# Prologue of a gated delta-rule decoder layer: identity fill and high parts of x on ScalarE, identity matrix loaded first

## What was changed

The fill of Zn moves from one GpSimd copy to four ScalarE copies, one for each sequence, as jobs "U" at slots 2, 6, 10 and 15. The copies that make xh_ move from VectorE to ScalarE and from slots 16 to 19 to slot 0; GpSimd's subtractions for xl_ are all at slot 16. The identity matrix is loaded ahead of x, and the other constants in two pieces behind it; TensorE waits for the identity and x before the transposes and for the other constants behind them.

```diff
-    "SX": [("high", "dve", 0), ("low", "pool", 0)],
+    "U": [("fill", "act", 0)],
+    "SX": [("high", "act", 0), ("low", "pool", 16)],
...
-FIRST = SX_JOBS + C_JOBS + [("A", 0, 0), ...] + N_JOBS + PREPARE[0]
-FIRST_SLOTS = [16, 17, 18, 19, 0, 2, 4, 6, 8, 10, 12, 14, 1, 3, 4, 5, 7, 16, 21,
-               19, 24, 20, 22, 20]
+FIRST = SX_JOBS + C_JOBS + [("A", 0, 0), ...] + N_JOBS + PREPARE[0] + [("U", b, 0) for b in range(B)]
+FIRST_SLOTS = [0, 0, 0, 0, 0, 2, 4, 6, 8, 10, 12, 14, 1, 3, 4, 5, 7, 16, 21,
+               19, 24, 20, 22, 20, 2, 6, 10, 15]
...
+                sp.dma_start(ident, consts[:, C_ID:C_ONE]).then_inc(in_x, 16)
                 for hf in range(2):
                     sp.dma_start(acc[:, 4 * hf:4 * hf + 4, :], xf[:, 4 * hf:4 * hf + 4, :]).then_inc(in_x, 16)
-                sp.dma_start(cst[:, :], consts).then_inc(in_c, 16)
+                sp.dma_start(cst[:, 0:C_ID], consts[:, 0:C_ID]).then_inc(in_c, 16)
+                sp.dma_start(cst[:, C_ONE:], consts[:, C_ONE:]).then_inc(in_c, 16)
...
-                pool.wait_ge(in_l, 16)
-                nc.gpsimd.tensor_copy(Zn[:, :, :, :, :].rearrange("p s n u t -> p (s n u) t"),
-                                      lev[:, LEVELS:LEVELS + 1, :].to_broadcast((P, 4 * B * (LEVELS - 1), P))).then_inc(unit_done, 1)
...
+                    if kind == "SX":
+                        of = slice(hf * HALF, (hf + 1) * HALF)
+                        act.wait_ge(xt_done[hf], 2)
+                        nc.scalar.copy(xh_[:, t, of], xT[:, t, of]).then_inc(x_high, 1)
...
+                    elif kind == "U":
+                        act.wait_ge(in_l, 16)
+                        nc.scalar.copy(Zn[:, t, :, :, :].rearrange("p n u t -> p (n u) t"), lev[
+                            :, LEVELS:LEVELS + 1, :].to_broadcast((P, 4 * (LEVELS - 1), P))).then_inc(unit_done, 1)
...
-                            dve.wait_ge(unit_done, 1)
+                            dve.wait_ge(unit_done, b + 1)
...
-                pe.wait_ge(in_c, 16)
                 for q in range(KT * 2):
                     k, hf = q % 2, q // 2
-                    pe.wait_ge(in_x, 32)
+                    pe.wait_ge(in_x, 48)
...
                 for hf in range(2):
                     pe.wait_ge(xt_done[hf], 2)
+                pe.wait_ge(in_c, 32)
```

More of the change, by code:

```diff
@@ L137 @@
 SX_JOBS = [("SX", k, half) for half in range(2) for k in range(2)]
-FIRST = SX_JOBS + C_JOBS + [("A", 0, 0), ("G", 0, 0), ("R", 0, 0), ("R", 0, 1), ("M", 0, 0)] + N_JOBS + PREPARE[0]
-FIRST_SLOTS = [16, 17, 18, 19, 0, 2, 4, 6, 8, 10, 12, 14, 1, 3, 4, 5, 7, 16, 21,
-               19, 24, 20, 22, 20]
+FIRST = SX_JOBS + C_JOBS + [("A", 0, 0), ("G", 0, 0), ("R", 0, 0), ("R", 0, 1), ("M", 0, 0)] + N_JOBS + PREPARE[0] + [("U", b, 0) for b in range(B)]
+FIRST_SLOTS = [0, 0, 0, 0, 0, 2, 4, 6, 8, 10, 12, 14, 1, 3, 4, 5, 7, 16, 21,
+               19, 24, 20, 22, 20, 2, 6, 10, 15]
 def first_pe(job):
@@ L625, in stage @@
                     kind, t, hf = j
-                    if name == "tap0":
+                    if kind == "SX":
+                        of = slice(hf * HALF, (hf + 1) * HALF)
+                        act.wait_ge(xt_done[hf], 2)
+                        nc.scalar.copy(xh_[:, t, of], xT[:, t, of]).then_inc(x_high, 1)
+                    elif name == "tap0":
                         act.wait_ge(pj_full[r], m + 1)
@@ L763, in link @@
                     dve.wait_ge(mask_chain, n[0])
-                dve.wait_ge(in_c, 16)
+                dve.wait_ge(in_c, 32)
                 dve.wait_ge(in_s, 16)
@@ L843, in stage @@
                     kind, t, hf = j
[L844 to L848, removed]
+                    if kind == "SA":
                         dve.wait_ge(wA_in[t], i * 32 + 32)
```

## The computation

```python
mixed = causal_conv_silu(x @ Wqkv, conv_w, seq_idx)      # 4 taps, cut at sequence starts
q, k, v = split(mixed); q, k = l2norm(q) * DK**-0.5, l2norm(k)
g = -exp(A_log) * softplus(x @ Wa + dt_bias); beta = sigmoid(x @ Wb)
def step(S, q, k, v, g, b, start):
    S = where(start, 0, S) * exp(g)
    S = S + outer(k, (v - k @ S) * b)
    return S, q @ S
y = rmsnorm(o * silu(x @ Wz)) * norm_w @ Wout
x = layernorm(x + y); x = layernorm(x + block(x)); x = layernorm(x + experts(x))
```

## The kernel as it stood

| what | value |
|---|---|
| median of 3 runs | 1292.2 us (1290.95 to 1292.48) |
| profiled execution | 1292.17 us, span 1290.4 us |
| TensorE busy | 1200.8 us (93%) |
| VectorE busy | 1034.7 us (80%) |
| ScalarE busy | 966.1 us (75%) |
| GpSimd busy | 698.3 us (54%) |

### Profiler output for the unedited kernel

How to read it: one execution, slowest core, us unless ns; L and a number is a source line. 1 busy time by engine, 2 the same in 40 slices (tenths; PEclk the granted TensorE clock), 3 DMA queues, 4 the chain that set the end, 5 groups by cost and what they waited for, 6 DMA issues and landing times. The chain is left out here.

```text
span 1290.4 us, 31886 instructions
## 1 busy us (share of the span) xinstructions
PE 1200.8 (93%) x10716; PEld 990.3 (77%) x10716; DVE 1034.7 (80%) x2237; ACT 966.1 (75%) x1799; POOL 698.3 (54%) x806
## 2 busy tenths in 40 slices
PE   3558999999999999999999999999999978989996
PEld 2236888888888888888888888888888866778886
DVE  6737898989999999999998989999998856553335
ACT  1459998999999999998999999999999623243332
POOL 3264756666566566565656666666665321035551
PEclk8779999999999999999999999999999988979999
DMA  3101102020101010110202020101010003011100
GB/s 97 45 1 59 50 2 67 2 65 16 49 16 49 16 49 16 49 34 31 65 0 65 0 65 15 50 16 49 16 49 9 3 9 82 1 49 50 49 0 33
DMA packets 52477, 44.87 MB, mean 35 GB/s; under 512 B 14256, under 2 KB 48048, under 8 KB 52432
## 3 DMA queue, kind: packets, MB, share of 16 engines
q1 hardware_dynamic: 51456, 44.20, 11.6%
q10 hardware_dynamic: 976, 0.10, 0.1%
HBM read 43.11 MB, written 1.18 MB: 34 GB/s over the span
## 5 line engine op out<-in xcount | busy, mean ns | idle before, releaser
L905 DVE SCALAR_TENSOR_TENSOR cv<-PJ,cw,cv 128x510 f32<-128x510 f32 (+2 forms) x384 | 284.2, 741 | 13.6 <-ACT cv L632 9.8
L718 ACT CAST both<-PS 128x512 f16<-128x512 f32 x320 | 185.6, 586 | 29.5 <-PE PS L1080 28.9
L922 DVE TENSOR_TENSOR Zn<-PS,lev 128x256 f16<-128x256 f32 x384 | 155.4, 419 | 33.3 <-PE PS L1069 31.8
L545 POOL TENSOR_TENSOR sq<-KQ 128x512 f32<-128x512 f32 x64 | 66.9, 1045 | 151.3 <-ACT ln L662 85.1
L885 DVE TENSOR_TENSOR AP<-PJ,Ex 128x512 f32<-128x512 f32 (+1 forms) x256 | 130.8, 549 | 15.4 <-PE PJ L1031 11.8
L1045 PE MATMUL PJ<-wO,yT 128*128 128x256 f32 x512 | 139.3, 397 | 0.0
L1080 PE MATMUL PS<-both,Zn 128*128 128x64 f16 x1536 | 129.7, 193 | 0.2 <-DVE Zn L922 0.2
L872 DVE SCALAR_TENSOR_TENSOR acc<-PJ,rs,acc 128x256 f32<-128x256 f32 x256 | 122.0, 478 | 4.5 <-PE PJ L1045 2.3
L1078 PE MATMUL PS<-Zn,both 128*128 128x64 f16 x1280 | 114.2, 193 | 7.2 <-POOL both L589 5.4
L1080 PEld LDWEIGHTS PS<-both,Zn 128*128 128x128 f16 x1536 | 100.9, 98 | 21.6 <-issue 13.7
L1069 PEld LDWEIGHTS PS<-both,Ah 128*128 128x128 f16 x1536 | 79.5, 98 | 47.4 <-issue 26.7
(11 more groups left out here) (198 smaller groups left out, 3586.7 us busy)
## 6 DMA issues: line engine op xcount, KB each, us to landing
Gb<-g_rows SPq DMA_DIRECT2D x32, 512.0 KB, 4.5
wA<-in_L_attn_Wqkv SPq DMA_DIRECT2D x64, 128.0 KB, 2.2
wZ<-in_L_attn_Wz SPq DMA_DIRECT2D x16, 256.0 KB, 2.7
wO<-in_L_attn_Wout SPq DMA_DIRECT2D x16, 256.0 KB, 2.7
wg<-in_L_ffn_Wg SPq DMA_DIRECT2D x8, 256.0 KB, 2.8
wu<-in_L_ffn_Wu SPq DMA_DIRECT2D x8, 256.0 KB, 3.1
wd<-in_L_ffn_Wd SPq DMA_DIRECT2D x8, 256.0 KB, 2.8
acc<-in_x SPq DMA_DIRECT2D x2, 512.0 KB, 4.7
```

The costliest lines, as they stand in the source:

```text
L718: nc.scalar.copy(new_columns(both[b], st[1]), PS[b][:, :].rearrange("p (x b w) -> p x b w", x=2, w=1 << st[1])).then_inc(act_step[b], 1)
L905: nc.vector.scalar_tensor_tensor(cv[hf][:, :, s:S], src, cw[:, t, TAPS - 1 - s:TAPS - s], cv[hf][:, :, s:S], ALU.mult, ALU.add).then_inc(p ...
L922: nc.vector.tensor_tensor(parted(Zn[:, b, n - 1, :, :], n, 0), packed(PS[b][:, 0:4 * H], n), mask.to_broadcast((P, 4, H >> n, 1 << n)), AL ...
```

## A guess before measuring

Before the first pass the prediction took a serial chain bounded by VectorE, with TensorE waiting 14.0 us. Its terms, -9.2 - 1.0 - 1.3 + 1.0 + 3.0 = -7.5 us, led to 1284.5 us, between 1280 and 1290.

## Timing with the edit

Change in run time: -0.46%.

The changed kernel took 1285.53 us (median of 5 runs, 1283.71 to 1287.67) against 1290.95 us before (now the median of 5 runs): ratio 0.9954, 95% interval 0.994 to 0.9969, a gain of 5.4 us. Measured again beside the experiments it took 1281.82 us against 1290.81 us: ratio 0.9935 (0.9922 to 0.9948), a gain of 9.0 us. A ratio is formed from fast runs alone and can differ from the quotient of the two medians in the fourth digit.

What follows compares the result with a forecast made beforehand.

Steps and rivals of the forecast that it cites:

- a sum of -7.5 us: Before the first pass: masks -9.2, loads -1.0, norms -1.3, low parts beside the masks +1.0, ScalarE pieces +3.0 us.
- The main cause: At the mask products before the first pass: VectorE is shut out while GpSimd fills the identity blocks; about 9.2 us go.
- The four low parts may hold the masks up by about 1 us: Before the first pass: GpSimd's four low parts of x, now run early, may delay the masks by about 1 us.
- One of 1.26 us off the norm chain: In the norms: low parts run early instead of between squares and scales, taking one of 1.26 us off that chain.
- x and the identity should land some 1 us sooner: At the initial loads: transposes no longer wait for the whole constants, so x and identity land some 1 us sooner.
- About 3 us for the ScalarE pieces: On ScalarE before the first pass: four fill pieces, 11.7 us in all; the last two, among taps, cost about 3 us.
- The forecast's worst case: At the taps and SiLU: all four ScalarE pieces delay the chain in full, 11.7 us against 10.5 us gained; 1293.5 us.
- The later passes are periodic, so the start shifts the end by nearly the same: In the passes after the start: being periodic, they carry the start's gain to the end at nearly the same size.

## Looking back

### Why the prediction was right, and which of its steps were not

The forecast was 1284.5 us, 7.7 us under the 1292.2 us of before, from a sum of -7.5 us (which gives 1284.7 us); 1285.53 us was measured, a gain of 5.4 us, and 1281.82 us with a gain of 9.0 us in a later measurement. The end was right; of the terms of the sum, the first held and four were mis-sized. By the traces told below the terms come to about -9.2 for the masks, +0.4 for the load order, -2.9 for the norms, +3.0 for the subtractions beside the masks and +0.7 for the pieces on ScalarE, -8.0 us in all: that four errors of 1.4 to 2.3 us left a sum off by 0.5 us is luck.

**The main cause held.** The measured gain is VectorE no longer waiting for GpSimd's fill of the identity blocks. With the fill put back on GpSimd and all else as changed, the kernel took 1291.47 us against 1289.87 us before; with the fill alone moved it took 1281.11 us against the same 1289.87 us. The three mask products fell from 10.51 to 1.34 us, 9.2 us, as forecast. The trace shows what is shut out: in the kernel before, a memset of VectorE that started 0.45 us into the copy took 0.70 us, as without it, while the products of two SBUF operands waited for the copy's end; with the fill put back, a count with a scalar operand that started with the copy took 10.60 us instead of 0.35 us.

The Trainium skill ("SBUF — State Buffer", section "Who interferes with whom") says that a VectorE instruction with two SBUF inputs contends with a GpSimd instruction that reads SBUF, that one in a two-port mode, which copies, casts and tensor_scalar can enter, contends with GpSimd, and that whichever is issued first holds the shared ports for the whole instruction while the other blocks. By that rule the products and the counts with two SBUF inputs are exposed, the first count and the copies can be, and the memset is not; the traces agree, with 10.51 and 10.60 us beside the fill, and with three copies of 3.65 us beside subtractions where one alone took 0.42 us, against 0.70 us for the memset. Who starts first is shown for the products only: the count of 10.60 us has its start 0.03 us ahead of the copy's in the trace, and waited all the same.

**"The four low parts may hold the masks up by about 1 us" was too small.** The low parts are GpSimd's four subtractions, moved ahead. They held the masks up 3.0 us: the counts ahead of the masks took 4.09 us in place of 1.35 us, and with the subtractions moved behind the masks the first tap, VectorE's first convolution step, started at 19.06 us instead of 22.1 us. Each of the three counts took 1.32 to 1.37 us, about as long as one subtraction of 1.29 us.

**"One of 1.26 us off the norm chain" was too small as well.** This is the subtraction that no longer stands between the scales and squares of the norms. In its second trace the changed kernel trailed the kernel with the fill alone moved by 3.6 us at the first tap and by 0.7 us at the first decayed product (VectorE's product behind the norms), so the early high and low parts give about 2.9 us back between the two; the comparison with a kernel of the same load order gives the same (3.2 and 0.3 us), the first trace of the changed kernel, at a lower granted clock, only 1.6 us. The forecast counted one subtraction on this chain, and there were two: in the kernel before, the first square of the norms also began behind one, at 57.54 us; with the subtractions early it ran at 32.2 us and the first logarithm waited only for ScalarE itself. The two misses nearly cancel: on one chip the changed kernel took 1281.82 us and the one without early parts 1282.04 us.

**"x and the identity should land some 1 us sooner" was wrong.** The transposes started at 8.67 us instead of 8.49 us, held by x itself; with the old order put back they started at 8.07 us. In the kernel before, x was there by about 6.6 us and only the constants, landing at 8.5 us, held the transposes; with the constants moved out of that wait and the identity queued ahead, the slower half of x took 7.0 us from issue to landing instead of 5.4 us. Over all traces the transposes started at 8.07 to 8.49 us with the old order and at 8.64 to 8.73 us with the new one. The forecast gave no duration for the load of x, and why it slowed stays open. With the fill on ScalarE, the new order put the first tap 0.4 us later than the old one (18.91 and 18.47 us).

**"About 3 us for the ScalarE pieces" was too much.** The fill ran on ScalarE in four pieces, each of 2.74 us (2.9 us forecast). With the fill alone moved, the lead over the kernel before was 9.4 us at the first tap (27.85 to 18.47 us), 9.9 us just ahead of the third piece (48.58 to 38.68 us), 8.0 us at ScalarE's last SiLU (56.91 to 48.90 us) and 8.7 us at the first decayed product. So the first two pieces took nothing that shows, as forecast, the last two took 1.9 us, and at the first decayed product 0.7 us of the lead was missing. The forecast's worst case, all four pieces delaying the taps in full (1293.5 us there, 1293.4 us by its own terms), did not come; part of the cost may be hidden, as TensorE's granted clock from 28 to 40 us was 0.98 with the fill alone moved and 0.55 before.

**"The later passes are periodic, so the start shifts the end by nearly the same" held only in part.** From the third load of the output weights on the offset stays within 0.4 us (-5.6 us at 251.64 us, -5.4 us at 978.78 us in the first measurement; -8.5 us at the latter load in the second). Before that, two traces of the same changed kernel that agree to 0.03 us at the first tap come 1.8 us apart by 92 us, where TensorE works in short bursts and one has the lower granted clock (0.50 is 1.2 GHz, 1.00 is 2.4 GHz), and 3.1 us by 252 us; what widened it behind 92 us is not shown. Behind the passes the first traces of before and after come 2.7 us further apart: the one of before ran the end of the last pass, from 1048 to 1056 us, at a granted clock of 0.65 and 0.50 and the other at 1.00. How often each kernel does so outside these traces stays open.

### What to carry to other kernels

When a VectorE instruction of known length takes as long as a GpSimd instruction beside it, price it at its length when GpSimd is idle and look at what else GpSimd will run there: here the subtractions moved ahead met the counts of the same masks. Before a load is moved out of a wait, look at how long the other load takes in the new order, not in the old. Here one program moved by 3 us between two traces with different granted clocks, as much as the subtractions cost at the first tap, so read a gain in a prologue by milestones, and run the same program twice before comparing two variants.

### What was not expected of the hardware

The same program, equal to 0.03 us at 22 us, was 3.1 us apart at 250 us. The four projection matmuls of line 996 that start at 29.27 us took 3.62 us in one trace, and 2.82 us from 29.29 us in the other. In the first the granted clock was 0.74 over 28 to 40 us, 0.62 over 56 to 84 us and 0.70 over 84 to 92 us, in the second 0.87, 0.71 and 1.00, where 0.5 is 1.2 GHz and 1 is 2.4 GHz. TensorE had been idle or in short bursts before each low stretch: in the first trace it waited 5.85 us ahead of 28 us, and was busy for 4.99 of the 16 us ahead of 56 us and 16.20 of the 28 us ahead of 84 us.

Beside a run of short GpSimd instructions VectorE was not shut out to the end of the run: beside four subtractions that took 5.17 us in all (1.29 us each), VectorE's three counts, of 0.35 to 0.50 us alone, ran about one to a subtraction, 1.32, 1.37 and 1.37 us, as if the two engines took turns.
